# The first attention item's row maxima from one product and a rectified difference product

**Trace summary.** The page is one execution under the profiler, slowest core; times in us unless marked ns, Lnnn a source line. Parts: engine busy times, 40 slices in busy tenths (PEclk is TensorE's granted clock), DMA queues, the critical chain, the costliest instruction groups (busy, mean ns, idle before and its releaser), DMA issues.

```text
span 513.1 us, 10422 instructions
## 1 busy us (share of the span) xinstructions
PE 492.3 (96%) x4170; PEld 228.3 (45%) x4170; DVE 442.9 (86%) x634; ACT 365.2 (71%) x705; POOL 78.5 (15%) x107
## 2 busy tenths in 40 slices
PE   7999999999889999999999999999999999998897
PEld 6454466765433334333333333333333333332576
DVE  5999979947989999998999999998999899921873
ACT  2817224456348888888888888888888888889421
POOL 4499800002210010002002000000000000000000
PEclk9999999999979999999999999999999999999999
DMA  8100000054300211002003003002000000000002
GB/s 212 48 3 2 6 3 2 0 210 156 126 3 14 73 43 43 2 19 68 3 3 83 3 3 83 1 2 67 20 1 3 2 2 3 2 3 0 1 20 63
DMA packets 14110, 17.97 MB, mean 35 GB/s; under 512 B 3599, under 2 KB 10174, under 8 KB 13550
## 3 DMA queue, kind: packets, MB, share of 16 engines
q1 hardware_dynamic: 13036, 16.58, 11.0%
q0 software_dynamic: 240, 0.46, 0.5%
q10 hardware_dynamic: 786, 0.27, 0.2%
HBM read 11.70 MB, written 5.24 MB: 33 GB/s over the span
## 4 chain that ended last, share of the span: by engine, by line
PE 88%; ACT 4%; DVE 3%; DMA 2%; SPq 2%; issue 1%; ACTq 0%
PE ps L1420 31%; PE ps L1475 28%; PE ps L1199 8%; PE ps L1209 7%; DVE mx L1061 3%; PE ps L1438 2%; PE ps L1221 2%; PE ps L1186 2%; PE ps L1246 1%; PE ps L1232 1%; PE ps L1395 1%; PE ps L1257 1%; ACT gate L806 1%; DMA fu_n<-in_L_attn_a_fuse_w 1%; PE ps L1459 1%
## 5 line engine op out<-in xcount | busy, mean ns | idle before, releaser
L1061 DVE TENSOR_REDUCE mx<-ps 128x1 f32<-128x1024 f32 x256 | 310.7, 1221 | 17.5 <-PE ps L1420 14.9
L1420 PE MATMUL ps<-kt,qt 62*128 62x512 f32 x512 | 186.0, 449 | 3.1 <-DVE mx L1061 2.7
L1438 PE MATMUL ps<-qt,kt 64*128 64x512 f32 x512 | 183.8, 451 | 0.1
L806 ACT ACTIVATE gate<-ps 128x512 f32<-128x512 f32 x256 | 138.3, 600 | 20.8 <-PE ps L1438 17.8
L806 ACT ACTIVATE acc<-ps 128x512 f32<-128x512 f32 x256 | 138.3, 602 | 18.5 <-PE ps L1438 13.8
L1420 PEld LDWEIGHTS ps<-kt,qt 62*128 62x128 f32 x512 | 76.3, 186 | 100.2 <-DVE mx L1061 67.2
L1475 PE MATMUL ps<-gate,val 128*32 128x256 f32 (+1 forms) x976 | 81.3, 405 | 3.8 <-ACT gate L806 3.8
L1475 PE MATMUL ps<-acc,val 128*32 128x256 f32 (+1 forms) x976 | 80.5, 402 | 0.9 <-ACT acc L806 0.9
L1438 PEld LDWEIGHTS ps<-qt,kt 64*128 64x128 f32 x512 | 75.7, 186 | 11.5 <-ACT gate L806 5.1
L1475 PEld LDWEIGHTS ps<-gate,val 128*32 128x32 f32 x976 | 19.3, 108 | 47.1 <-issue 23.8
L1475 PEld LDWEIGHTS ps<-acc,val 128*32 128x32 f32 x976 | 19.2, 108 | 45.4 <-ACT acc L806 24.1
(11 more groups left out here) (192 smaller groups left out, 415.5 us busy)
## 6 DMA issues: line engine op xcount, KB each, us to landing
qt<-q_scr SPq DMA_DIRECT2D x64, 64.0 KB
kt<-k_scr SPq DMA_DIRECT2D x32, 128.0 KB
x<-in_L_attn_a_x SPq DMA_DIRECT2D x4, 256.0 KB, 5.6
q_scr<-attn SPq DMA_DIRECT2D x4, 256.0 KB, 2.5
k_scr<-attn SPq DMA_DIRECT2D x4, 256.0 KB, 2.6
q_scr<-gate SPq DMA_DIRECT2D x4, 256.0 KB, 2.1
k_scr<-gate SPq DMA_DIRECT2D x4, 256.0 KB, 2.3
qt<-nm_s SPq DMA_DIRECT2D x64, 4.0 KB
```

What stands on the lines that cost most here:

```text
L806: act.activation(pexp[step % NPB][:, j, :], bank(e_bank(slot)), ACT.Exp, scale=SCALE).then_inc(e_read, 1)
L1061: dve.tensor_reduce(mx[:, item % 2, at:at + 1], pair(lo), AX.X, ALU.max).then_inc(m_read, 1)
L1420: mm = pe.matmul(bank(m_banks(M_UNIT[u])[keys]), qt[r][rows, half, jj, c * P:(c + 1) * P], kt[r][rows, jj, keys, :], start=True, stop=True)
L1438: pe.matmul(bank(e_bank(slot)), kt[r][rows, jj, s // TC, s % TC * P:(s % TC + 1) * P], qt[r][rows, half, jj, :], start=True, stop=True).th ...
```

**Starting point.**

- time, median of 3: 515.28 us
- profiled execution: 514.88 us, span 513.1 us
- busy share of the span: TensorE / VectorE / ScalarE / GpSimd: 96% / 86% / 71% / 15%
- all 256 `unit_max` reductions (128 x 1024): 310.7 us, 1221 ns each
- chain that ended last, share by engine: TensorE 88%, ScalarE 4%, VectorE 3%, DMA 2%
- 118 to 123 us of the span, VectorE / ScalarE busy: 3.95 / 1.82 of 5 us
- 123 to 135 us, VectorE / ScalarE busy: 11.36 / 6.93 of 12 us
- 135 to 146 us, VectorE / TensorE busy: 11.00 / 7.23 of 11 us
- 153 to 200 us (loop), TensorE / VectorE busy: 46.46 / 44.81 of 47 us

**Computes.**

```python
x = x + attn_a(layernorm(x))      # convolutions and linear layers, x is 2 x 1024 x 128
x = x + ffn(layernorm(x))
x = x + attn_b(layernorm(x))      # 16 heads of width 8, 1024 tokens, 2 batches
x = x + ffn(layernorm(x))

def attn_b(x):
    qkv = (x @ qkv_w.T + qkv_b).reshape(B, S, H, 3 * hd)
    q, k, v = ...                                # each H, B, hd, S
    scores = einsum('hbds,hbdt->hbst', q, k) / sqrt(hd)
    w = softmax(scores, axis=-1)                 # needs a maximum over 1024 keys for each query
    attn = einsum('hbst,hbdt->hbsd', w, v)
    return attn.reshape(B, S, E) @ out_w.T + out_b
```

**Patch.** Only the 16 units of item 0 are computed in another way, with the order of the lead-in around them. The difference of the two halves of the keys, k1 - k0, is formed by four VectorE instructions (`key_difference`) and loaded by eight DMAs into a new tile `kdt`, four issued by GpSimd and four by ScalarE. A unit is then one product q.k0 and one product q.(k1 - k0), each into one bank; ScalarE rectifies the second into SBUF (`rises`), and VectorE adds the first and takes the maximum over 512 columns in one instruction (`unit_rise`), since max(a, b) = a + relu(b - a). The products are issued in pairs that lie on different rows of the array. Normalising the last chunk goes from ScalarE to GpSimd, the ScalarE parts of q and k of the last chunk go behind the negation, their second parts on GpSimd and their stores behind the shift, the load of the exponential's table ahead of the negation, and nine 128-column products that nothing reads stand between the six units of item 1.

```diff
-EARLY_MBANKS = ((4, 5), (2, 3))
-LEAD_MBANKS = ((6, 7), (0, 1), (2, 3), (4, 5), (6, 7), (2, 3), (4, 5), (6, 7))
...
-PAIRED = 14
-SPARE_BANKS = {HT: 2, HT + 2: 1, HT + 4: 1}
-LEAD_READ = {HT: PAIRED, HT + 2: HT, HT + 4: HT}
-TURN_FIRST_AT = HT + 2
+ND = HT
+D_BANKS = (2, 4)
+BASE_BANKS = (3, 5, 6)
+V_BANKS = (6, 7, 7, 7)
+FIRST_TURN_BANK = 3
+NRD = 3
+TURN_FIRST_AT = HT + 1
...
-QK_BANKS = ((2, 3), (4, 5), (0, 1), (0, 1))
+QK_BANKS = ((2, 3), (4, 5), (0, 1), (0, 2))
+def turn_bank(i):
+    return 0 if i == TURN_QKV + NCH - 1 else i % 2
...
+        kdt = sb("kdt", [P, RJ, CH], F32R)
+        kd_s = [w[:, :, :].rearrange("p m d -> p (m d)") for w in (in_n, in_T)]
...
-        pexp = [gate[:, 0, :, :], gate[:, 1, :, :], acc[:, 0, :, :], acc[:, 1, :, :]]
+        pexp = [acc[:, 0, :, :], acc[:, 1, :, :], gate[:, 0, :, :], gate[:, 1, :, :]]
...
+        spare = xr[:, :, :].rearrange("p i d -> p (i d)").rearrange("p (n c) -> p n c", c=CH)
+        rise = [spare[:, i, :] for i in range(NRD)]
+        kd_part, kd_full = spare[:, 0, :], spare[:, 1, :]
+        o_tok = spare[:, NRD, :]
...
+        def load_difference(queue, a):
+            queue.wait_ge(consts_ready, 2 * NBUF + 2)
+            queue.wait_ge(kd_ready, 1)
+            rows = slice(a * HALF, a * HALF + RJ * HD)
+            for i in range(PARTS):
+                for w in range(PARTS):
+                    at = a * HALF + i * PARTS * HD + w
+                    queue.dma_start(kdt[at:at + PARTS * HD - 1:PARTS, :, :].bitcast(F32),
+                                    kd_s[w][rows, :]).then_inc(kd_in[a], 16)
...
             load_quad(1)
+            load_shift(0)
             store_parts(2)
             store_parts(3)
-            load_shift(0)
...
+            def normed_last():
+                pool.wait_ge(xn_ready, NCH * 2 + 3)
+                pool.wait_ge(coef_ready, 2)
+                for i in range(TC * (NCH - 1), NT):
+                    ins = pool.tensor_scalar(h[:, i, :], x[:, i, :], small[:, 2, 2, i:i + 1], small[:, 2, 3, i:i + 1],
+                                             ALU.mult, ALU.add)
+                ins.then_inc(xn_ready, 1)
+            load_difference(pool, 0)
+            normed_last()
+            quad_v(0)
+            quad_v(1)
+            split_shift(0)
             second_part(2, 0)
             second_part(2, 1)
-            quad_v(0)
             second_part(3, 0)
             second_part(3, 1)
-            quad_v(1)
-            split_shift(0)
...
+            def rises(lo, hi):
+                for u in range(lo, hi):
+                    if u == 0:
+                        act.wait_ge(kd_ready, 1)
+                    if u >= NRD:
+                        act.wait_ge(m_read, u - NRD + 1)
+                    act.wait_ge(d_mm, u + 1)
+                    act.activation(rise[u % NRD], bank(D_BANKS[u % len(D_BANKS)]), ACT.Relu).then_inc(d_read, 1)
             rectify_square(3)
+            load_difference(act, 1)
             stds(2, 2)
             normed(2, 2)
             v_out(0)
             turn_copy(TURN_QKV + 2)
+            rises(0, 2)
+            stds(2, 3)
+            rises(2, 4)
             v_out(1)
-            stds(2, 3)
-            first_parts(2)
-            normed(2, 3)
+            rises(4, 6)
+            first_parts(2, 0, 1)
+            rises(6, 8)
+            first_parts(2, 1, 2)
+            rises(8, 10)
             v_out(2)
+            rises(10, 12)
             turn_copy(TURN_QKV + 3)
-            first_parts(3)
+            rises(12, 14)
             v_out(3)
+            rises(14, ND)
+            act.activation(warm[:, :], ident[:, 0:1], ACT.Exp)
...
             negate(0)
-            act.activation(warm[:, :], ident[:, 0:1], ACT.Exp)
-            for i in range(2):
-                act.wait_ge(scr_done[i], 2 * STORED)
+            first_parts(3)
             for hn in range(NI):
                 n, half = divmod(hn, 2)
                 for s in range(BT):
                     step = hn * BT + s
                     if step >= NPB:
                         act.wait_ge(pv_mm, step - NPB + 1)
+                    if step == NPB // 2:
+                        for i in range(2):
+                            act.wait_ge(scr_done[i], 2 * STORED)
                     if n and half == 0 and s == TURN_O_AT:
                         take_o(n - 1)
                     for at, j in enumerate(heads(hn, s)):
...
+            def key_difference():
+                settled(dve.scalar_tensor_tensor(out=kd_part, in0=bank(QK_BANKS[1][1]),
+                                                 scalar=ob_T[:, ROW_B + BK:ROW_B + BK + 1], in1=qk_s[0][:, 1, 0, :],
+                                                 op0=ALU.add, op1=ALU.subtract))
+                dve.sem_inc(kd_mid, 1)
+                settled(dve.tensor_tensor(kd_full, kd_part, qk_s[0][:, 1, 1, :], ALU.subtract))
+                settled(dve.tensor_copy(kd_s[0].bitcast(F32R), kd_full))
+                dve.tensor_tensor(kd_s[1].bitcast(F32R), kd_full, kd_s[0], ALU.subtract).then_inc(kd_ready, 1)
+            def unit_rise(u):
+                c, jj, a = u // 4, u // 2 % 2, u % 2
+                at = (2 * a + jj) * TC + c
+                dve.wait_ge(m_mm, M_UNIT[u] + 1)
+                dve.wait_ge(d_read, u + 1)
+                dve.tensor_tensor_reduce(out=rise[u % NRD], in0=bank(BASE_BANKS[u % len(BASE_BANKS)]), in1=rise[u % NRD],
+                                         scale=1.0, scalar=LOWEST, op0=ALU.add, op1=ALU.max,
+                                         accum_out=mx[:, 0, at:at + 1]).then_inc(m_read, 1)
...
+            key_difference()
             take_stats(2)
             norm(2, 2)
-            take_tokens(TOK_F1, 3)
-            unit_max(0)
-            dve.wait_ge(tok_read, TOK_F1[3] + 1)
-            chunk_stats(2, 3)
-            unit_max(1)
+            take_stats(3)
+            unit_rise(0)
+            unit_rise(1)
             norm(2, 3)
-            for u in range(2, NU):
+            for u in range(2, ND):
+                unit_rise(u)
+            for u in range(ND, NU):
...
+            def rise_pair(p):
+                for u in (2 * p, 2 * p + 1):
+                    c, jj, a = u // 4, u // 2 % 2, u % 2
+                    rows = slice(a * HALF, a * HALF + SHIFT_ROW)
+                    if u >= len(D_BANKS):
+                        pe.wait_ge(d_read, u - len(D_BANKS) + 1)
+                    pe.matmul(bank(D_BANKS[u % len(D_BANKS)]), qt[0][rows, 0, jj, c * P:(c + 1) * P], kdt[rows, jj, :],
+                              start=True, stop=True).then_inc(d_mm, 1)
+            def base_pair(p):
+                for u in (2 * p, 2 * p + 1):
+                    c, jj, a = u // 4, u // 2 % 2, u % 2
+                    rows = slice(a * HALF, a * HALF + SHIFT_ROW)
+                    if u >= len(BASE_BANKS):
+                        pe.wait_ge(m_read, u - len(BASE_BANKS) + 1)
+                    pe.matmul(bank(BASE_BANKS[u % len(BASE_BANKS)]), qt[0][rows, 0, jj, c * P:(c + 1) * P],
+                              kt[0][rows, jj, 0, :], start=True, stop=True).then_inc(m_mm, 1)
...
+                if step == 0 and lo_q == 0:
+                    pe.wait_ge(full_ready, 4)
...
-            fc(3, TURN_F1, WIDE_F1, 2, KH)
+            fc(3, TURN_F1, WIDE_F1, 2, 3)
+            pe.wait_ge(kd_mid, 1)
+            fc(3, TURN_F1, WIDE_F1, 3, KH)
             proj(2, 0, TOK_F1)
             proj(3, 0, TOK_F1)
             pe.wait_ge(wide_read, WIDE_F1 + KH * NCH)
             v(0)
-            unit(0)
             turn_h(2, TURN_QKV + 2)
-            unit(1)
+            pe.wait_ge(qk_in[0], loads(0))
+            for a in range(2):
+                pe.wait_ge(kd_in[a], 16 * PARTS * PARTS)
+            rise_pair(0)
+            base_pair(0)
+            rise_pair(1)
             v(1)
-            unit(2)
+            pe.wait_ge(tok_read, TOK_V[0] + 1)
+            base_pair(1)
+            rise_pair(2)
             qk(2, 0, 1)
-            unit(3)
+            base_pair(2)
+            rise_pair(3)
             qk(2, 1, 2)
-            unit(4)
-            v(2, 0, 2)
-            unit(5)
-            v(2, 2, TC)
-            unit(6)
-            unit(7)
-            pe.wait_ge(full_ready, 2)
+            base_pair(3)
+            rise_pair(4)
+            v(2)
+            base_pair(4)
+            rise_pair(5)
+            pe.wait_ge(full_ready, 1)
             turn_h(2, TURN_QKV + 3)
-            unit(8)
-            v(3, 0, 2)
-            unit(9)
+            base_pair(5)
+            rise_pair(6)
+            v(3)
+            base_pair(6)
+            rise_pair(7)
+            base_pair(7)
+            pe.wait_ge(d_read, ND)
+            unit(HT)
             qk(3, 0, 1)
-            unit(10)
-            unit(11)
+            turn_max(0)
+            pe.wait_ge(tok_read, TOK_V[-1] + 1)
+            unit(HT + 1)
             qk(3, 1, 2)
-            unit(12)
-            v(3, 2, TC)
-            unit(13)
```

(69 more changed lines are left out.)

**Estimate beforehand.** VectorE's back-to-back 1024-column maxima were taken to bound the lead-in. 515.3 - 5.5 (earlier turn) - 0.7 (unread products) = about 509.1 us; predicted 509.0 us, range 505.5 to 513.0.

**Outcome.** New time over old: 1.0106, so slower.

The kernel after the change takes 521.62 us (median, 520.59 to 522.46) against 516.32 us for the kernel before on the same chips; the ratio is 1.0106, 95% interval 1.0073 to 1.0139. The profiled execution after has a span of 518.8 us, before 513.1 us.

What follows compares the result with a forecast made beforehand.

Steps and rivals of the forecast that it cites:

- VectorE's price of a unit: Lead-in, item 0's 16 units: 512-column operation with maximum at 0.75 to 0.85 us instead of 1.18; VectorE 18.9 to about 12.8 us.
- nearly full together: Lead-in, item 0: VectorE about 12.8 us and ScalarE about 13.3 us, neither fully hiding the other.
- item 0's last read: End of item 0's units in the lead-in: about 119.4 + 14.3 = 133.7 us instead of 139.2.
- The turn: Item 0's maxima turned on TensorE, at 139.87 us before: to come some 5.5 us sooner, travel of the shift unchanged.
- TensorE's product count stays, and pairs on different rows overlap: Lead-in on TensorE: same number of products, pairs on different rows overlapping; no time of its own entered.
- that loss of 2.3 us: Clock at 0.55 between 146 and 153 us in the kernel before, taken as some 2.3 us lost, partly recoverable.
- the six units of item 1 would still end about when the shift lands: Lead-in behind item 0: item 1's six units, 7.1 us, still end about when the shift lands, so the lead holds.
- The unread products: Products nothing reads, in the lead-in: may save part of the 2.3 us lost to the low clock, counted as 0.7 us.
- the loop passes an offset on whole: Loop behind the lead-in: full on TensorE, it passes the lead-in's gain on whole.
- The way to a slower time that was named: Lead-in: GpSimd's difference loads land late and the reduction costs as much as 1024 columns; turn 2 us later, about 517 us.

**Why the prediction was wrong.**

The prediction was 509.0 us, range 505.5 to 513.0; measured were 521.6 us against 516.3 us before, ratio 1.0106.

The main cause of the slower time: TensorE's clock fell to the lower of its two levels (1.2 instead of 2.4 GHz) ahead of the shift's travel. The turn is the transposition of item 0's maxima on TensorE; the shift is those maxima on their way to the loop by DMA. The new units and their order left TensorE idle 0.33 and 1.42 us between 132.4 and 134.7 us, waiting for VectorE's last reads; these two waits are all that it lacked from 123 to 135 us (10.25 of 12 us busy, before 11.99). At 136.7 us the clock fell, and it came back at 157.2 us. At the half clock the five remaining units of item 1, the last two k products and the nine unread products filled TensorE to 149.15 us, so the loop started 3.5 us later than before although the shift left 3.6 us sooner. With five unread products in that one wait and nothing else changed, the clock stayed at 1.00, item 1's maxima turned 8.3 us sooner, and the kernel took 511.1 us, ratio 0.9902 to the kernel before (0.9865 to 0.9939). With the last q projection, needed anyway, moved into the wait instead, it took 510.6 us, ratio 0.9893 (0.9844 to 0.9941). The wait makes the fall likely and not certain: of fourteen executions that left it open two kept a mean granted clock of 0.993, the others had 0.970 to 0.987; of 23 with it filled one had 0.983, the others 0.990 or more.

The Trainium skill, on its page "TensorE: Matmul & The Clock Gate", section "What's actually happening", says that "the default state is throttled, and activity releases the throttle". The trace agrees for the fall, which follows a wait and is gone when the wait is filled; it agrees less for the return, since the profile shows TensorE without a gap from 134.70 to 151.4 us and the clock at 0.50 from 136.7 us on, up to 157.2 us. What brought it back no run takes apart.

Step by step:

- VectorE's price of a unit was forecast at 0.75 to 0.85 us instead of 1.18. Right in kind, and dearer than it was: 0.62 us from start to start.
- VectorE and ScalarE were forecast to be nearly full together, with item 0's last read at 133.7 us. ScalarE was (11.51 of 12 us from 123 to 135 us); VectorE was not (8.83), it waited for TensorE's products ahead of most pairs of units. The read ended at 134.6 us: the stretch from first to last read took 14.25 us, as the 14.3 forecast, though at another price of a unit and with waits in it, which is partly luck; the first read started at 120.31 us, 0.9 us later than forecast.
- The turn was forecast 5.5 us sooner; it came 3.56 us sooner. The last read itself came 5.2 us sooner: before, it ended at 139.8 us, and not at 139.2 us, as the prediction had it, which is only where TensorE went idle. The missing part is TensorE's order: before, the turn followed the last read after 0.1 us; now it followed after 1.75 us, since the first unit of item 1, which itself waited until 134.70 us, and two products of together 1.05 us stood between. With these two moved ahead of the wait the turn came at 135.5 instead of 136.3 us.
- The step that failed: TensorE was entered as "TensorE's product count stays, and pairs on different rows overlap", as if that only made room. Its wait ahead of the turn cost it its clock, and by that made it the engine that held up the loop: from the turn to the loop's start took 12.8 us, before 5.75 us. The profile before had shown the same thing in small, where the clock fell at 145.5 us within a wait of 1.53 us on VectorE, and the prediction read that loss of 2.3 us only as something to win back.
- That the six units of item 1 would still end about when the shift lands failed as well, in small. In no trace did the loop wait for the shift. Before, it waited for VectorE's maxima, which ran to 145.48 us, while the core's DMA engines moved nothing from 144.0 us on. With the clock held, TensorE's own work between turn and loop (five units, two products, nine unread products) took 7.3 us, so 1.6 us of the earlier turn was lost even then.
- The unread products were entered as 0.7 us saved. The kernel before had nine of them as well, three ahead of the turn and six behind it; the change only moved them. At the lower clock they delayed the loop: without them it started 8.6 us after the turn instead of 12.8, and the kernel was level with the one before (ratio 0.9999, 0.9965 to 1.0034). They stand behind the place where the clock falls, so they could not prevent it. With the clock held, one trace with them kept it through the loop's start and one without them lost it from 145.9 to 149.3 us, and they cost as much as they brought (20.5 against 20.6 us from turn to turn).
- That the loop passes an offset on whole was right: +4.1 us at item 1, +4.0 us at item 15.
- The way to a slower time that was named, late loads of the differences and a dear reduction, did not happen: the first unit started at 118.97 us, 0.9 us later than before (at most 2.1 us later in the other traces with the differences loaded), and the reduction was cheap.
- The last 1.7 us of the longer span come from a lower clock on eight products near 481 us (low from 481.5 to 484.9 us). The same loss stood in the traces without the nine products and with the q projection moved into the wait, and not in the kernel before nor in the other three, though TensorE's waits ahead of these products were the same in all seven (0.9, 1.1, 0.3 and 0.7 us). So it does not hang on the wait ahead of the turn; what sets it stays open.

**What to carry to other kernels.**

When an engine that feeds on TensorE is made faster, read TensorE's own idle times next: a gap of a microsecond or two ahead of dense work can cost several at the half clock (here 1.42 us of waiting cost 8.3 us by item 1's turn). Fill that gap first with products that are needed anyway, by order; unread products belong into the gap and not behind it, since once the clock had fallen they lengthened the stretch by 4 us. Look at the clock of several executions, not of one trace: the same waits kept it in some and lost it in others.

**What the runs showed of the hardware that was not expected.**

- Once fallen, the clock stayed at 0.50 for 20.5 us (136.7 to 157.2 us) though TensorE had almost no gap in them; without the unread products it returned at 154.6 us, in the kernel before at 152.4 us, and where it fell just behind the loop's start after 3.4 us (145.9 to 149.3).
- The clock does not follow from the waits alone. In the kernel before TensorE waited 0.51, 0.67, 0.28 and 0.67 us between 137 and 143.4 us and kept it; the fall came at 145.5 us. In the tail, waits of 0.9, 1.1, 0.3 and 0.7 us, the same in all seven traces, kept it in four and lost it for 3.4 us in three.
- The addition with maximum over 128 x 512 with one operand in PSUM took 0.69 us, no more than a plain addition of that shape, and started every 0.62 us. The maximum is read by an instruction of its own of 0.08 us. The Trainium skill says so on its page "VectorE: DVE Perf Modes", section "Two Vector instructions with no wait between them": an operation that also writes out its accumulator is two instructions; the trace agrees.
- Two 62-row products on different halves of the rows started together and, where nothing held them up, took 0.39 to 0.50 us as a pair, the next pair following 0.23 to 0.34 us behind; two on the same rows took 0.73 us.
